# Keys kept block-diagonal, with 16 score products in place of 32, and another interleaving of two units

## The edit

The keys get a zeroed tile of shape pair x 2 x tokens. The first head of a pair is written to partitions 0 to 63 of its plane 0, the second to partitions 64 to 127 of its plane 1, and the rest stays zero. One product of 128 partitions then gives the scores of both heads of a pair: 16 products of 128 columns in a score call instead of 32 of 64. A key chunk is evicted by two ScalarE instructions of 64 partitions each instead of one of 128. The tile is no longer doubled, so `keys_out` waits for the scores of the unit before by group of heads. A score call now takes the eight heads of one group of four pairs, so it waits for the chunks of that group alone, and the host orders the heads of Wv and Wo to suit. The order of the calls in `body` changes on POOL, ACT, DVE and PE.

```diff
-        kT = sb("kT", [P, 2, NPAIR, WIN + L])
+        kT = sb("kT", [P, NPAIR, 2, WIN + L])
...
-            nc.gpsimd.memset(kT[:, :, :, 0:WIN], 0.0).then_inc(S["prepared"], 1)
+            nc.gpsimd.memset(kT[:, :, :, :], 0.0).then_inc(S["prepared"], 1)
...
+            def keys_out(x, c, r):
...
+                kind, half, grp = chunk(c)
+                need(act, S["turned"], x.u * 8 + (c + 1))
+                need(act, S["scored"], (x.u - 1) * 4 + 3 + grp)
+                rows = slice(r * DH, (r + 1) * DH)
+                nc.scalar.activation(kT[rows, 4 * grp:4 * grp + 4, r, WIN + half * P:WIN + (half + 1) * P],
+                                     ps_turn[rows, :].rearrange("p (c t) -> p c t", c=4), ACT.Copy)\
+                    .then_inc(S["k_upper" if r else "turned_out"], 1)
...
             # ACT, body
+                exp_gate(x)
+                next_weights(y, 4)
+                keys_out(y, 7, 1)
                 exp(y, 1)
                 high_half(x)
...
                 square_centred(y)
-                next_weights(x, 1)
-                turned_out(x, 1)
+                keys_out(x, 1, 0)
+                keys_out(x, 1, 1)
                 square(x, 6)
                 norm_root(y)
...
             # PE, turn_qk and score
                 need(pe, S["turned_out"], x.u * 8 + c)
+                need(pe, S["k_upper"], x.u * 4 + c // 2)
...
-                need(pe, S["turned_out"], x.u * 8 + (4 * half + 4))
+                need(pe, S["turned_out"], x.u * 8 + (2 * k + 2))
+                need(pe, S["k_upper"], x.u * 4 + (k + 1))
...
-                rows = slice(e * DH, (e + 1) * DH)
-                for h in range(NPAIR):
+                for c in range(NPAIR // 2):
                     for w in range(4):
                         q0 = half * P + w * WIN
-                        mm = nc.tensor.matmul(bank[w * WIN:(w + 1) * WIN, h * KEYS:(h + 1) * KEYS],
-                                              qT[rows, x.q, h, q0:q0 + WIN], kT[rows, x.q, h, q0:q0 + KEYS],
+                        mm = nc.tensor.matmul(bank[w * WIN:(w + 1) * WIN, c * P:(c + 1) * P].rearrange("p (r n) -> p r n", r=2),
+                                              qT[:, x.q, 4 * e + c, q0:q0 + WIN], kT[:, 4 * e + c, :, q0:q0 + KEYS],
                                               start=False, stop=True, skip_group_check=True)
...
             # PE, body
+                score(y, 3)
                 weigh(y, 0)
+                query_key(x, 0)
                 turn_probs(y, 1)
                 lower(y, 3)
-                query_key(x, 0)
...
                 turn_qk(x, 0)
+                query_key(x, 6)
                 mean(y)
-                query_key(x, 6)
                 turn_qk(x, 1)
+                variance(y)
                 query_key(x, 7)
-                variance(y)
...
                 turn_qk(x, 7)
+                score(x, 2)
+                turn_output(y)
                 lower(x, 1)
-                turn_output(y)
-                score(x, 2)
                 turn_probs(x, 0)
-                score(x, 3)
                 lower(x, 2)
```

More of the change, by code:

```diff
@@ L937, in local_transformer @@
             "loaded_wo", "loaded_ffn", "xs_hi_ready", "xs_lo_ready", "projected", "rotated", "squared", "summed",
-            "ss_floored", "logged", "rooted", "rn_steps", "added", "scaled", "turned", "turned_out", "v_projected",
+            "ss_floored", "logged", "rooted", "rn_steps", "added", "scaled", "turned", "turned_out", "k_upper", "v_projected",
             "v_out", "v_kept", "vw_in0", "vw_in1", "vw_in2", "vw_in3", "scored", "maxed", "lowered", "exped",
@@ L1124, in body @@
             def body(x, y):
[L1125 to L1133, removed]
                 scale(y, 2)
                 add(y, 5)
+                zero_values(y, 4)
                 scale(y, 3)
@@ L1138, in body @@
                 scale(y, 4)
+                zero_values(y, 6)
                 scale(y, 5)
+                zero_values(y, 7)
                 add(y, 6)
-                zero_values(y, 6)
-                zero_values(y, 7)
+                scale(y, 6)
                 mix(x, 0)
+                add(y, 7)
+                next_rotation(x)
                 mix(x, 1)
[L1145 to L1148, removed]
                 scale(y, 7)
-                next_rotation(y)
                 norm(y, 0)
@@ L1153, in body @@
                 norm(y, 2)
+                mix(x, 2)
                 add(x, 0)
                 norm(y, 3)
+                mix(x, 3)
                 add(x, 1)
@@ L1158, in body @@
                 sum_mix(x)
+                zero_values(x, 0)
+                zero_values(x, 1)
+                zero_values(x, 2)
+                zero_values(x, 3)
+                add(x, 3)
+                scale(x, 0)
+                scale(x, 1)
+                add(x, 4)
             pipeline(body)
@@ L1200, in turned_out @@
                 need(act, S["scored"], (x.u - 1) * 4)
-                first = half * P + (WIN if kind else 0)
-                nc.scalar.activation((kT if kind else qT)[:, x.q, 4 * grp:4 * grp + 4, first:first + P],
+                nc.scalar.activation(qT[:, x.q, 4 * grp:4 * grp + 4, half * P:(half + 1) * P],
                                      ps_turn[:, :].rearrange("p (c t) -> p c t", c=4), ACT.Copy)\
                     .then_inc(S["turned_out"], 1)
+            def keys_out(x, c, r):
+                if not x.there:
+                    return
+                kind, half, grp = chunk(c)
[5 more added lines that the diff above has]
+                    .then_inc(S["k_upper" if r else "turned_out"], 1)
             def value_out(x, n):
@@ L1320, in body @@
             def body(x, y):
+                exp_gate(x)
+                next_weights(y, 4)
+                keys_out(y, 7, 1)
                 exp(y, 1)
                 high_half(x)
-                next_weights(y, 5)
                 probs_out(y, 0)
                 exp(y, 2)
+                next_weights(y, 5)
                 heads_taken(y, 0)
                 probs_out(y, 1)
-                exp_gate(x)
                 exp(y, 3)
+                square(x, 0)
                 heads_out(y, 0)
-                square(x, 0)
                 heads_taken(y, 1)
                 probs_out(y, 2)
+                heads_out(y, 1)
                 square(x, 1)
-                heads_out(y, 1)
                 heads_taken(y, 2)
@@ L1343, in body @@
                 value_out(x, 1)
-                square_mix(x)
                 heads_out(y, 3)
@@ L1347, in body @@
                 square(x, 4)
+                next_weights(x, 0)
+                square_mix(x)
+                next_weights(x, 1)
                 turned_out(x, 0)
                 square(x, 5)
-                next_weights(x, 0)
+                next_weights(x, 2)
                 square_centred(y)
-                next_weights(x, 1)
-                turned_out(x, 1)
+                keys_out(x, 1, 0)
+                keys_out(x, 1, 1)
                 square(x, 6)
@@ L1357, in body @@
                 roots(x, 1)
+                next_weights(x, 3)
                 square(x, 7)
+                keys_out(x, 3, 0)
+                keys_out(x, 3, 1)
+                affine(y)
                 value_out(x, 2)
-                turned_out(x, 3)
-                affine(y)
                 value_out(x, 3)
-                next_weights(x, 2)
                 roots(x, 2)
@@ L1368, in body @@
                 gelu(y, 2)
-                next_weights(x, 3)
-                turned_out(x, 5)
+                keys_out(x, 5, 0)
+                keys_out(x, 5, 1)
                 exp_table(y)
@@ L1373, in body @@
                 turned_out(x, 6)
-                next_weights(x, 4)
-                turned_out(x, 7)
+                keys_out(x, 7, 0)
             act.wait_ge(S["prepared"], f.PREPARED + 1)
@@ L1512, in turned_out @@
                 need(dve, S["scored"], (x.u - 1) * 4)
-                first = half * P + (WIN if kind else 0)
-                nc.vector.tensor_copy((kT if kind else qT)[:, x.q, 4 * grp:4 * grp + 4, first:first + P],
+                nc.vector.tensor_copy(qT[:, x.q, 4 * grp:4 * grp + 4, half * P:(half + 1) * P],
                                       ps_turn[:, :].rearrange("p (c t) -> p c t", c=4)).then_inc(S["turned_out"], 1)
@@ L1617, in body @@
             def body(x, y):
-                top(y, 2)
+                gate_logits(x)
+                gate_probs(x)
+                next_weights(y, 4)
+                low_half(x)
+                total(y, 2)
                 top(y, 3)
[L1620 to L1623, removed]
+                rotate(x, 0)
+                rotate(x, 1)
+                total(y, 3)
                 next_weights(y, 5)
-                rotate(x, 0)
-                total(y, 3)
-                rotate(x, 1)
+                sum_squares(x, 0)
                 rotate(x, 2)
-                sum_squares(x, 0)
                 sum_squares(x, 1)
@@ L1634, in body @@
```

(36 more changed lines are left out.)

## The program it belongs to

```python
def attn_layer(x, Wqkv, qs, ksc, Wo):
    q, k, v = jnp.split(x @ Wqkv, 3, -1)           # then split into 16 heads of 64
    q = l2norm(q) * qs; k = l2norm(k) * ksc
    q = q * cos * scale + rotate_half(q) * sin * scale
    k = k * cos * inv + rotate_half(k) * sin * inv
    # local_attention, w = 32: each window sees itself and the one before
    sim = jnp.einsum('bhwie,bhwje->bhwij', bq, bk2) * QK_SCALE
    sim = jnp.where(mask, -jnp.finfo(sim.dtype).max, sim)
    attn = jax.nn.softmax(sim, -1)
    out = jnp.einsum('bhwij,bhwje->bhwie', attn, bv2)
    return out @ Wo
# ffn_layer: layer norm, x @ W1, a * gelu(gate), @ W2
```

## The kernel as it stood

| | |
|---|---|
| median of the timed runs | 640.77 us |
| profiled execution, its own time | 643.09 us |
| its span on the core shown | 641.1 us |
| PE busy | 529.2 us (83%), 7658 matmul records |
| DVE busy | 453.1 us (71%) |
| ACT busy | 359.3 us (56%) |
| POOL busy | 329.2 us (51%) |
| chain that ended last | PE 58%, POOL 9%, issue 8%, DVE 5%, ACT 2% |

### One profiled run, no edit

The page is one execution under the profiler, slowest core; times in us unless marked ns, Lnnn a source line. Parts: engine busy times, 40 slices in busy tenths (PEclk is TensorE's granted clock), DMA queues, the critical chain, the costliest instruction groups (busy, mean ns, idle before and its releaser), DMA issues.

```text
span 641.1 us, 18887 instructions; the slowest of 8 cores (624.0 to 641.1 us)
## 1 busy us (share of the span) xinstructions
PE 529.2 (83%) x7658; PEld 408.6 (64%) x7658; DVE 453.1 (71%) x988; ACT 359.3 (56%) x716; POOL 329.2 (51%) x301
## 2 busy tenths in 40 slices
PE   0973437679997989899898899988989989899975
PEld 0763332456775767777677677776767768677753
DVE  3299883763985777887777787776677888777612
ACT  2332223423683676666766667665666677766543
POOL 3060322941884555666655656555474675745510
PEclk9985655665997999999999999998899999999997
DMA  7731003530126162333713337134354330543400
GB/s 148 239 82 54 3 3 78 182 98 10 56 69 174 30 182 53 110 91 111 206 45 96 96 109 211 49 99 92 109 155 106 91 101 4 160 102 92 109 2 8
DMA packets 25382, 61.15 MB, mean 95 GB/s; under 512 B 3920, under 2 KB 7248, under 8 KB 24528
## 3 DMA queue, kind: packets, MB, share of 16 engines
q1 hardware_dynamic: 25296, 59.95, 34.5%
HBM read 47.09 MB, written 12.85 MB: 93 GB/s over the span
## 4 chain that ended last, share of the span: by engine, by line
PE 58%; POOL 9%; issue 8%; DVE 5%; ACT 2%; POOLq 0%; DVEq 0%; ACTq 0%
PE bank L1680 10%; PE bank L1741 9%; PE bank L1780 8%; PE bank L1807 6%; POOL qk L1082 5%; PE bank L1846 5%; PE bank L1718 5%; PE bank L1764 4%; PE bank L1797 3%; POOL qk L1072 3%; PE bank L1735 3%; PE bank L1856 2%; PE bank L1751 2%; ACT kT L1202 1%; DVE rot_a L1411 1%
## 5 line engine op out<-in xcount | busy, mean ns | idle before, releaser
L1072 POOL TENSOR_TENSOR qk<-rot_a,rot_b 128x512 f32<-128x512 f32 x96 | 125.1, 1309 | 55.8 <-DVE rot_b L1417 38.0
L1082 POOL TENSOR_TENSOR qk<-qk,rn 128x512 f32<-128x512 f32 x96 | 101.1, 1063 | 67.7 <-DVE rn L1442 66.0
L1091 POOL TENSOR_TENSOR pr<-pr,prec 128x512 f32<-128x512 f32 x48 | 55.2, 1149 | 79.9 <-DVE prec L1476 79.9
L1411 DVE TENSOR_TENSOR rot_a<-bank,rot 128x512 f32<-128x512 f32 x96 | 66.2, 689 | 31.6 <-PE bank L1680 28.1
L1193 ACT ACTIVATE sq<-bank 128x512 f32<-128x512 f32 x96 | 57.3, 597 | 52.4 <-DVE rot_b L1417 47.2
L1680 PE MATMUL bank<-w_hi,xs_hi 128*128 128x512 f32 x144 | 70.7, 491 | 11.6 <-ACT sq L1193 8.1
L1718 PE MATMUL bank<-ident,qk 128*128 128x128 f32 x384 | 61.3, 283 | 8.3 <-POOL qk L1082 4.0
L1417 DVE TENSOR_TENSOR rot_b<-bank,rot 128x512 f32<-128x512 f32 x96 | 65.2, 680 | 0.0
L1425 DVE TENSOR_REDUCE ss<-sq 128x8 f32<-128x512 f32 x96 | 63.1, 678 | 1.2
L1718 PEld LDWEIGHTS bank<-ident,qk 128*128 128x128 f32 x384 | 46.6, 145 | 25.9 <-POOL qk L1082 16.2
L1741 PE MATMUL bank<-kT,qT 64*32 64x64 f32 x3072 | 58.4, 228 | 3.5 <-issue 3.5
(11 more groups left out here) (217 smaller groups left out, 1085.6 us busy)
## 6 DMA issues: line engine op xcount, KB each, us to landing
value_scratch<-v SPq DMA_DIRECT2D x24, 512.0 KB, 3.2
stage<-in_wqkv SPq DMA_DIRECT2D x6, 1536.0 KB, 6.8
vw_first<-value_scratch SPq DMA_DIRECT2D x36, 256.0 KB, 4.8
vw_last<-value_scratch SPq DMA_DIRECT2D x36, 256.0 KB, 5.1
d_band<-in_band SPq DMA_DIRECT2D x8, 512.0 KB, 7.6
wb<-in_wb_all SPq DMA_DIRECT2D x6, 576.0 KB, 5.8
wb<-in_wb_all SPq DMA_DIRECT2D x6, 512.0 KB, 4.6
vw_first<-value_scratch SPq DMA_DIRECT2D x12, 192.0 KB, 4.0
```

The source lines that it names most:

```text
L1072: nc.gpsimd.tensor_tensor(qk[:, c % QK_SLOTS, :], rot_a[:, c % 2, :], rot_b[:, c % 2, :], ALU.add)\
L1082: nc.gpsimd.tensor_tensor(y, y, rn[:, x.q, 8 * c:8 * c + 8].unsqueeze(2).to_broadcast([P, 8, DH]), ALU.mult).then_inc(S["scaled"], 1)
L1091: nc.gpsimd.tensor_tensor(y, y, prec[:, k % 2, :].unsqueeze(2).to_broadcast([P, NPAIR, KEYS]), ALU.mult).then_inc(S["normed"], 1)
L1411: nc.vector.tensor_tensor(rot_a[:, c % 2, :].rearrange("p (h d) -> p h d", h=8), ps_proj[c % 2][:, :].rearrange("p (h d) -> p h d", h=8), ...
```

## On the chip

Run time went down by 3.0%.

The kernel after takes 620.51 us, the median of four runs (620.24 to 621.39), against 640.1 us before (four runs, 637.72 to 642.16). The ratio is 0.9698, with a 95% interval of 0.9661 to 0.9734.

What follows compares the result with a forecast made beforehand. TensorE was taken to bound the transformer stages, its few waits ended by other engines. The sum 640.8 - 1 - 2 - 9 - 2 + 4 + 4 = 634.8 gave a forecast of 635 us, range 622 to 647.

Steps and rivals of the forecast that it cites:

- 48 calls give back about 1 us: Score calls on TensorE: halving the products barely shortens a call, 1.10 to 1.08 us; 48 x 0.02, about 1 us saved.
- Fewer instructions spare 2 us of "issue" stalls: TensorE's score line, with 3.5 us of issue stalls: fewer instructions may spare some, counted as 2 us saved.
- 9 us of waits for the residual and the keys: TensorE's waits for the residual (6.7 us) and evicted keys (4.7 us): the new order mostly removes them, about 9 us saved.
- 2 us of the wait for the variance: TensorE's 9.8 us wait for the root of the variance: the new order saves 2 us of it.
- Four more evictions on ScalarE cost 4 us: Split key evictions, each half 0.6 us: 29 us more ScalarE work, nearly all beside TensorE's work; 4 us charged.
- The zeroing costs 4 us at the start: Zeroing the keys grows from 512 to 4608 elements, some 4.7 us, and delays ScalarE's first instruction: 4 us charged.
- Slower by half of the 29 us of evictions, 653 us: Second key evictions delay transposes, exponentials and squares TensorE awaits; half of 29 us lands on the path: 653 us; slower 0.21.

## Looking back

### Why the prediction was wrong

The main cause of the gain is that the block-diagonal keys halve the instructions of the score calls, and TensorE then no longer runs out of instructions. The kernel before lost 8.5 us a core in such stalls between 165 and 575 us (median of eight cores). About 7.8 us more remain of its ten middle units (407.3 less 391 at the undisturbed pace, less 8.5). Up to 5.1 us of that is the clock, which stood at its lower level for 10.2 us of these units on the median core, each time next to a stall; for the rest, some 3 us, no cause is shown. The kernel after has no stall of note, its clock never falls there, and its ten middle units take 391.3 us in place of 407.3. With only the score products of the kernel after cut back to 32, each over all 128 partitions, the stalls came back (12.5 us), the ten units took 405.9 us and the kernel was at 0.9892 of the time before, 2.0% above the kernel after. With the new keys in the old order the ratio to the kernel before was 0.9682, against 0.9698 for the whole change; with the new order and the old keys it was 0.9939. So the keys carry the gain.

A second cause, not much smaller, is the clock in the first unit. The median core took 47.1 us for it before and 38.5 us after. With the old kernel's 32 products merely taken over 128 partitions instead of 64 it took 40.7 us, the clock was at its upper level from about 142 us on all eight cores instead of 158 us on six of them, and the kernel was at 0.9842 of the old time (0.9788 to 0.9896).

Point by point:

- *A score call is not shortened by the new form, so 48 calls give back about 1 us.* Right: a call lasts 1.08 us after and lasted 1.10 us.
- *Fewer instructions spare 2 us of "issue" stalls.* This is the step that failed. The mechanism was named and its size missed by several times: the term should have been 8.5 us of stalls, and with what came with them 16 us in the ten middle units. I took the row of the score line alone, 3.5 us, where the same core had 4.5 us in the weighing and 1.4 us in a transpose from the same shortage; those calls were not changed, and their stalls went as well. And I did not price what a stall does afterwards: the unit with a stall of 1.7 us took 6.4 us more than its neighbour, since the clock fell by half for 10 us.
- *What 128 partitions in place of 64 do beyond a call's duration.* Left out of the sum: I priced 64 against 128 partitions by duration only, and they differ in what the clock does, 6.4 us in the first unit.
- *The new order wins 9 us of waits for the residual and the keys, and 2 us of the wait for the variance.* Wrong. The first two waits went or shrank, but others came: 5.7 us for the squares, 4.4 us for the gelu and 2.7 us for the low half of the input. Waits for other engines were 21.9 us before and 25.2 us after, and an undisturbed unit stayed at 39.1 us. These 11 us, which did not come, brought the forecast nearer to the measured time by luck: without them its sum is 645.8 us.
- *Four more evictions on ScalarE cost 4 us.* Near: each half lasts 0.59 us, as forecast, and with the new keys in the old order the regular unit took 39.6 us instead of 39.1, some 6 us over twelve units. The new order hides that again, to 39.1, though the timed ratios of the two orders with the new keys do not differ beyond their intervals.
- *The zeroing costs 4 us at the start.* Too much: it took 3.9 us where 4.7 was said, and the first score call came 1.3 us later; with the zeroing alone 2.4 us.
- *Slower by half of the 29 us of evictions, 653 us.* It did not happen. The figure does not follow from the sum either: with 14.5 us in place of the 4 charged it gives 645.3 us.

By core medians the parts add up to 1.3 later, and 8.6, 16.0 and 0.8 us earlier, 24.1 us in all. The timed 19.6 us is less, since the metric is the slowest core: after, two cores still had a first unit of 43.9 and 45.4 us, with a mean granted clock of 0.81 and 0.78 in it. From 26 to 186 us their clock stood at 0.81 where it was not at 0.50, and only then rose to 1.00. In all four timed runs the slowest core had a mean clock of 0.902 to 0.905, where most others had over 0.92; why is not known.

What the stalls are, no row says outright: "issue" means only that no wait is shown. The runs show that they grow with the number of TensorE's instructions (at most 0.5 us a core with 6122 matmul records; medians of 4.4 to 12.5 us with 7658 and the values' transfers in place) and shrink to 3.8 us when the values are neither stored nor loaded back. The trace shows what ends them: each of the 50 stalls of over 0.25 us in the kernel before ended 1.2 to 1.8 us after a packet of the queue that loads instructions had landed, and that queue moved 61 packets in the slow forms and 49 in the fast one, about 250 records of TensorE's products and weight loads to a packet. So TensorE waited for its next instructions. The Trainium skill, "Runtime: NRT & Kernel Launch", section "Instruction fetch mechanics", says that each sequencer fetches its instructions in blocks by a DMA queue of its own, and that this is mostly hidden. The first half agrees with the queue's packets. The second agrees by count, as the eight cores loaded 348 packets in that stretch and 50 of them ended a stall, but these few cost 8.5 us a core. What delays a single load is argued and not shown: that leaving out the transfers takes away over half of the stalls points to the transfers, but no load was seen waiting behind one.

### What to carry to other kernels

Count a TensorE stretch by its instructions as well as by its columns: two forms of equal duration differ if one needs half the instructions, above all where large DMA transfers run beside it. Add up the "issue" rows of all lines of an engine, not those of the changed line, and look at the granted clock behind each stall, since in the ten middle units the clock cost up to 5.1 us beside 8.5 us of stalls. A stall of this kind can be told by its place: TensorE stops in the middle of a burst of products, waits for no engine, and goes on 1.2 to 1.8 us after a packet of the instruction queue has landed. Where a product can fill all 128 partitions with zeros, at the same duration, it may be worth it for the clock after a ragged start alone (the first unit took 38.5 us with such zeros and 32 products).

### What the runs showed of the hardware that was not expected

- A score call of 64 records over 64 or 128 partitions and one of 32 records with twice the columns all last 1.08 to 1.10 us.
- In the first unit the clock of the kernel before was at 0.50 from 138 to 158 us on core 3 although TensorE was busy for 19 of 20 us; with the same number of products over all 128 partitions it was at 1.00 from 142 us. The Trainium skill, "TensorE: Matmul & The Clock Gate", section "What's actually happening", says that the clock is set by how busy TensorE has been; here the busy time was about the same in both, and the filled rows made the difference in when the clock came back. Where it was at 1.00 before the first score call, on core 0 of the kernel before, calls of 64 rows did not bring it down.
- After a stall of 1.7 us the clock fell to 0.50 for 10 us, over 8 of them unbroken work, on a core that had run at 1.00 for over 200 us. All 18 falls of the kernel before between 165 and 575 us began within 1.5 us of the end of an issue stall of 0.9 us or more.
- All 50 issue stalls of over 0.25 us in that stretch ended 1.2 to 1.8 us after a packet of the instruction queue had landed, and many at the same matmul record on several or all of the cores.
- The granted clock is not always 0.50 or 1.00: on two cores of the kernel after it stood at 0.81 up to 186 us, and a score call there took 1.26 us in place of 1.08.
- Evicting 64 partitions of 512 elements took ScalarE 0.59 us, and 128 partitions 0.60 us.
